# Expert tiles that start from the counts of six chunks, a second chunk in the score banks, and an order that ends W W N N

## The diff under test

- **Early tiles.** Of the 16 wide tiles five (`EARLY`) now come first and are listed by the counts of the first six chunks (`SEEN`): after six chunks at least five full tiles of 512 rows exist, however the tokens fall. `list_early` (VectorE, 15 instructions, behind chunk 6) makes owners and rows of these five and sets `s_early`. SP waits for `s_early` and for all weights' splits, loads five weights, waits for the scatters of chunks 0 to 5, and picks three tiles. TensorE goes from the chunk loop to the tiles with no wait for the list and no `keep_clock(8)`.
- **The rest.** The list of the other 18 tiles, `list_rest`, runs in three parts on VectorE after the second `low_c` of tiles 0, 1 and 2. SP waits for `s_where` within the third tile, before the first weights of tile 5, then loads the second weights of tile 4, and only then picks tile 5, for which it also waits for the fillers and for the scatters of chunks 6 and 7.
- **Fillers and results.** All nine filler writes are SP's, behind the first three picks; all eight result loads are SP's.
- **The second chunk.** Its first up half goes to the score banks (`hidden(1, 0)`), which are free until score 0; so it runs before chunk 0's down products, and its second half before score 0. The bias product goes to `dx` instead. The split of chunk 2 moves behind the eviction of chunk 0. ScalarE's eviction is cut in two (`evict_main`, `evict_part`).
- **Order.** The tiles end W W N N instead of W N W N.
- The last expert's weight split runs one chunk earlier, as do two stage loads; the input loads for the end come in tiles 5 to 8 instead of 2 to 5.

```diff
+SEEN = 6
+EARLY = -(-(TOPK * SEEN * TILE - EXP * (TILE - 1)) // TILE)
+WIDE, NARROW = 16 - EARLY, 7
+REST = WIDE + NARROW
+TILES = EARLY + REST
...
-ORDER = list(range(WIDE - NARROW))
-for n in range(NARROW):
+ORDER = list(range(REST, TILES)) + list(range(WIDE - NARROW))
+for n in range(NARROW - 2):
     ORDER += [WIDE - NARROW + n, WIDE + n]
+ORDER += [WIDE - 2, WIDE - 1, WIDE + NARROW - 2, WIDE + NARROW - 1]
...
-        bias_at = sc[SHARED:P, 3, RANK:RANK + SEQS]
+        bias_at = dx[SHARED:P, 0:SEQS]
+        sc_flat = sc[:, :, :].rearrange("p r n -> p (r n)")
...
+        def hidden(c, g):
+
+            return sc_flat if (c, g) == (1, 0) else hp[:, g, :]
...
-            sp.wait_ge(s_where, 1)
-            load_weights(0, 0, w1, s_w1)
-            load_weights(0, 1, w2, s_w2)
-            for i in range(1, NW):
+            sp.wait_ge(s_early, 1)
+            sp.wait_ge(s_ffn_lo, EXP)
+            for i in range(NW - 1):
                 load_weights(i, 0, w1, s_w1)
-            sp.wait_ge(s_fillout, 16 * (EXP + 1))
-            for c in range(CHUNKS):
+                load_weights(i, 1, w2, s_w2)
+            load_weights(NW - 1, 0, w1, s_w1)
+            for c in range(SEEN):
                 sp.wait_ge(s_spread[c], 16 * RPT * TOPK)
             for i in range(NPICK):
                 load_picked(sp, i)
-            load_weights(1, 1, w2, s_w2)
-            for i in range(TILES):
+            sp.wait_ge(s_filler, 2)
+            sp.dma_start(slots[FILL_UNIT * UNIT:(FILL_UNIT + 2) * UNIT, :].rearrange("(p r) w -> p (r w)", p=P),
+                         filler[:, :, :].rearrange("p r w -> p (r w)")).then_inc(s_fillout, 16)
+            write_fillers(sp, range(EXP))
+
+            def next_picked(i):
                 if i + NPICK < TILES:
+                    if i + NPICK == EARLY:
+                        sp.wait_ge(s_where, 1)
+                        sp.wait_ge(s_fillout, 16 * (EXP + 1))
+                        for c in range(SEEN, CHUNKS):
+                            sp.wait_ge(s_spread[c], 16 * RPT * TOPK)
                     sp.wait_ge(c_tin, i + 1)
                     sp.wait_ge(c_words, i + 1)
                     load_picked(sp, i + NPICK)
+
+            for i in range(TILES):
+                if i + NPICK != EARLY:
+                    next_picked(i)
                 if i + NW < TILES:
+                    if i + NW == EARLY:
+                        sp.wait_ge(s_where, 1)
                     sp.wait_ge(c_up, 2 * i + 2)
                     load_weights(i + NW, 0, w1, s_w1)
                 if i + NW - 1 < TILES:
                     wait(sp, c_down, i)
                     load_weights(i + NW - 1, 1, w2, s_w2)
+                if i + NPICK == EARLY:
+                    next_picked(i)
...
-            for g in range(0, GROUPS, 2):
+            for g in range(GROUPS):
                 load_results(sp, g)
...
             high_a(0, 1)
-            split_x(2)
+            gelu_a(1, 0)
+            high_a(1, 0)
             high_cexp(1)
...
-            evict_y(0)
-            act.wait_ge(s_fc_lo, 2)
+            evict_main(0)
+            split_x(2)
+            evict_part(0)
...
+            def list_early():
...
+                link(dve.tensor_reduce(wholes[:, :], whole[:, :, :], AX, ALU.add))
...
+                dve.tensor_scalar(where_i[:, REST:TILES], early_at[:, :], float(FILL_UNIT), float(UNIT),
+                                  ALU.min, ALU.mult).then_inc(s_early, 1)
...
+                if s == SEEN:
+                    dve.tensor_tensor(seen[:, :], run[:, :, 0], room[:, :], ALU.subtract)
                 if s == CHUNKS:
                     dve.tensor_copy(end_i[:, :], run[:, :, 0]).then_inc(s_end, 1)
-                low_ffn(s - 1)
+                if s < CHUNKS:
+                    low_ffn(s - 1)
+                if s + 1 == CHUNKS:
+                    low_ffn(s)
+                    list_early()
                 if s + 2 < CHUNKS:
                     split_x(s + 2)
                 if s < CHUNKS:
                     evict_y(s)
...
                 if i < TILES:
                     low_c(i, 1)
+                if i < 3:
+                    list_rest(i)
...
             up_a(0, 0)
-            up_a(0, 1)
             pe.wait_ge(s_load[6], 16)
             pe.wait_ge(s_hot, 1)
             pe.matmul(bias_at, cexp_bias[:, :], seq_hot[:, :], start=True, stop=True).then_inc(s_bias, 1)
+            up_a(0, 1)
+            up_a(1, 0)
             pe.wait_ge(s_fc_lo, 2)
             down_main(0, 0)
+            pe.wait_ge(s_biasc, 1)
             down_part(0, 0)
             down_main(0, 1)
             down_part(0, 1)
-            up_a(1, 0, [0])
+            up_a(1, 1)
...
                 score(s - 1)
-                if s == 1:
-                    up_a(1, 0, [1])
-                    up_a(1, 1)
-                    rank(0)
                 if s < CHUNKS:
                     down_main(s, 0)
+                    if s == 1:
+                        rank(0)
                     down_part(s, 0)
...
-            pe.wait_ge(s_where, 1)
-            keep_clock(8)
             turn_in(0)
```

More of the change, by code:

```diff
@@ L175, in build @@
         jump = sb("jump", [P, LISTS])
[L176 to L179, removed]
+        passed = sb("passed", [P, REST, LISTS])
+        skipped = sb("skipped", [P, REST, LISTS])
+        lists_past = sb("lists_past", [P, REST])
+        in_odd = sb("in_odd", [P, REST])
+        seen = sb("seen", [P, EXP])
+        whole = sb("whole", [P, EXP, MAXU // 2])
+        wholes = sb("wholes", [P, EXP])
+        wholes_upto = sb("wholes_upto", [P, EXP])
+        wholes_left = sb("wholes_left", [P, EXP])
+        taken_max = sb("taken_max", [P, EXP])
+        taken = sb("taken", [P, EXP])
+        early_off = sb("early_off", [P, EXP + 1])
+        early_jump = sb("early_jump", [P, EXP])
+        early_past = sb("early_past", [P, EARLY, EXP])
+        early_skip = sb("early_skip", [P, EARLY, EXP])
+        early_at = sb("early_at", [P, EARLY])
+        whole_at = sb("whole_at", [P, MAXU // 2])
+        rest_unit = sb("rest_unit", [P, EXP])
+        rest_units = sb("rest_units", [P, EXP])
+        rest_pairs = sb("rest_pairs", [P, EXP])
         owner_f = sb("owner_f", [P, TILES])
         owner_i = sb("owner_i", [P, TILES], I32)
-        where_f = sb("where_f", [P, TILES])
-        where_t = sb("where_t", [P, TILES])
-        where_o = sb("where_o", [P, TILES])
+        where_f = sb("where_f", [P, REST])
+        where_t = sb("where_t", [P, REST])
+        where_o = sb("where_o", [P, REST])
         where_i = sb("where_i", [P, TILES], I32)
@@ L302, in _ @@
                     load_cexp(s + 2)
+                if s == 3:
+                    load_stage(2)
                 if s == 4:
-                    load_stage(2)
-                if s == 5:
                     load_stage(3)
[L307 to L310, removed]
             def load_weights(i, which, dst, sems):
@@ L341, in _ @@
                     load_weights(i + NW - 1, 1, w2, s_w2)
-                if i >= 2 and i - 2 < XPARTS:
-                    part = slice((i - 2) * NEAR // XPARTS, (i - 1) * NEAR // XPARTS)
-                    sp.wait_ge(s_ffn_lo, EXP)
+                if i + NPICK == EARLY:
+                    next_picked(i)
+                if i >= EARLY and i - EARLY < XPARTS:
+                    k = i - EARLY
+                    part = slice(k * NEAR // XPARTS, (k + 1) * NEAR // XPARTS)
                     sp.dma_start(x_rows[:, part, :].rearrange("p j d -> p (j d)"),
@@ L502, in _ @@
                 if s < CHUNKS:
-                    evict_y(s)
-            write_fillers(act, range(EXP // 2, EXP))
+                    evict_main(s)
+                    evict_part(s)
             def gelu_c(i, g):
@@ L661, in _ @@
                     low_a(s + 1, 0)
-            link(dve.tensor_tensor(count[:, :], run[:, :, 0], room[:, :], ALU.subtract))
-            link(dve.tensor_tensor(over[:, :, :], count[:, :].unsqueeze(2).to_broadcast((P, EXP, MAXU)),
-                                   fill[:, :].unsqueeze(1).to_broadcast((P, EXP, MAXU)), ALU.is_gt))
-            dve.tensor_reduce(units[:, :], over[:, :, :], AX, ALU.add)
-            link(dve.tensor_reduce(pairs_of[:, :],
-                                   over[:, :, :].rearrange("p e (m two) -> p e m two", two=2)[:, :, :, 1],
-                                   AX, ALU.add))
@@ L758, in keep_clock, with up_a @@
                     pe.matmul(hp[:, 0, 0:TILE], ones_b[:, :], wide, start=True, stop=True)
-            def up_a(c, g, halves=range(GB)):
+            def up_a(c, g):
                 pe.wait_ge(a_xhi, c + 1)
-                wait(pe, a_lo, 2 * (c - 1) + g + 1)
-                for n in halves:
+                if (c, g) != (1, 0):
+                    wait(pe, a_lo, 2 * (c - 1) + g + 1)
+                for n in range(GB):
                     f = g * GB + n
```

151 lines of the change are left out of this document (95 added, 56 removed).

## The computation

```
# first network, per sequence b (expert weights by indices[b])
h = gelu(x @ fc1_w.T + fc1_b)                       # 128 -> 512
shared = h @ fc2_w.T + fc2_b                        # 512 -> 96
expert_x = h @ experts_w[indices].T + experts_b     # 512 -> 32
y = concat(shared, expert_x)                        # 128

# second network, per token
scores = y @ router_w.T                             # 8 experts
top_v, top_i = top_k(scores, 2)
routing_w = softmax(top_v)
for e in range(8):
    w_e = sum(where(top_i == e, routing_w, 0))
    out += gelu(y @ expert_w1[e].T) @ expert_w2[e].T * w_e
return x + out
```

## The kernel as it stood

| | us |
|---|---|
| time, median of 3 runs (lowest, highest) | 287.49 (286.69, 287.59) |
| profiled execution: its own time | 286.61 |
| profiled execution: span in the trace | 284.9 |
| busy: PE, PEld, DVE, ACT, POOL | 218.3, 172.0, 180.9, 160.1, 145.0 |
| scatters of the chunks (L389), 64, busy | 65.6 |
| scatters of the results (L397), 78, busy | 76.7 |

### Profiler output for the unedited kernel

The page is one execution under the profiler, slowest core; times in us unless marked ns, Lnnn a source line. Parts: engine busy times, 40 slices in busy tenths (PEclk is TensorE's granted clock), DMA queues, the critical chain, the costliest instruction groups (busy, mean ns, idle before and its releaser), DMA issues.

```text
span 284.9 us, 4353 instructions
## 1 busy us (share of the span) xinstructions
PE 218.3 (77%) x1096; PEld 172.0 (60%) x1096; DVE 180.9 (64%) x482; ACT 160.1 (56%) x231; POOL 145.0 (51%) x162
## 2 busy tenths in 40 slices
PE   6786999999997050077999999999999999981000
PEld 1564777777774010065888888888888888861000
DVE  3558388898876840017767777776776777761095
ACT  5748689899883200037777667766676568550000
POOL 3003717777777777200266666567565474466100
PEclk9997999999999557559999999999999999997555
DMA  4367404378211487255588996767877877411498
GB/s 149 92 222 250 123 12 121 103 227 243 77 48 57 149 314 292 69 182 185 197 275 308 322 330 248 262 239 247 312 277 256 306 246 275 151 38 37 161 387 335
DMA packets 27369, 57.88 MB, mean 203 GB/s; under 512 B 5288, under 2 KB 10416, under 8 KB 27346
## 3 DMA queue, kind: packets, MB, share of 16 engines
q1 hardware_dynamic: 20898, 45.43, 46.1%
q0 software_dynamic: 4544, 8.54, 9.4%
q10 hardware_dynamic: 1904, 3.65, 3.5%
HBM read 20.42 MB, written 13.97 MB: 121 GB/s over the span
## 4 chain that ended last, share of the span: by engine, by line
PE 50%; POOL 15%; DVE 11%; issue 10%; DMA 6%; ACT 5%; SPq 2%; POOLq 1%; DVEq 0%; ACTq 0%
PE hp L877 17%; PE dn L890 16%; POOL slots L389 14%; PE dn L779 4%; PE hp L769 4%; PE dx L792 3%; DVE hs L719 3%; PE dx L858 3%; PE sc L865 2%; ACT hs L513 2%; DVE x_rows L750 2%; DVE x_rows L749 2%; DMA ffn<-results 2%; PE sc L806 1%; DVE hs L552 1%
## 5 line engine op out<-in xcount | busy, mean ns | idle before, releaser
L397 POOL DMA_INDIRECT results<-y_rows,back x78 | 76.7, 983 | 72.3 <-DVE y_rows L731 52.9
L389 POOL DMA_INDIRECT slots<-y_rows,slot x64 | 65.6, 1025 | 46.8 <-issue 39.5
L877 PE MATMUL hp<-xs,w 128*128 128x512 f32 (+1 forms) x276 | 64.4, 369 | 4.2 <-DVE hs L719 2.7
L508 ACT ACTIVATE hp<-hp 128x1024 f32<-128x1024 f32 (+1 forms) x46 | 40.5, 881 | 42.5 <-PE hp L877 42.4
L890 PE MATMUL dn<-hs,w 128*128 128x512 f32 (+1 forms) x276 | 64.1, 368 | 0.0
L877 PEld LDWEIGHTS hp<-xs,w 128*128 128x128 f32 x276 | 47.7, 191 | 15.2 <-issue 4.2
L719 DVE TENSOR_TENSOR hs<-hp,hs 128x1024 fp32r<-128x1024 f32 (+1 forms) x46 | 48.6, 1056 | 7.7 <-ACT hs L513 7.6
L890 PEld LDWEIGHTS dn<-hs,w 128*128 128x128 f32 x276 | 45.7, 189 | 7.2
L513 ACT ACTIVATE hs<-hp 128x1024 fp32r<-128x1024 f32 (+1 forms) x46 | 41.3, 899 | 0.8
L779 PE MATMUL dn<-hs,fc 128*96 128x512 f32 x96 | 26.8, 417 | 5.0 <-DVE hs L552 5.0
L703 DVE TENSOR_TENSOR xs<-dx,xs 128x512 fp32r<-128x512 f32 (+1 forms) x23 | 14.0, 608 | 25.4 <-ACT xs L520 25.4
(11 more groups left out here) (110 smaller groups left out, 214.5 us busy)
## 6 DMA issues: line engine op xcount, KB each, us to landing
w<-ffn SPq DMA_DIRECT2D x46, 512.0 KB, 3.4
picked<-slots SPq DMA_DIRECT2D x16, 264.0 KB, 3.2
x_raw<-in_xT SPq DMA_DIRECT2D x8, 256.0 KB, 3.2
cexp_raw<-in_cexpT SPq DMA_DIRECT2D x32, 64.0 KB, 2.1
x_rows<-in_w1T SPq DMA_DIRECT2D x4, 512.0 KB, 4.8
x_rows<-in_w2T SPq DMA_DIRECT2D x4, 512.0 KB, 5.8
x_rows<-in_x SPq DMA_DIRECT2D x4, 512.0 KB, 6.0
ffn<-results SPq DMA_DIRECT2D x4, 512.0 KB, 8.1
```

Of the source, the lines that this page charges most:

```text
L389: pool.indirect_dma_start(out=slots, out_offset=bass.IndirectOffsetOnAxis(ap=slot[:, c, n:n + 1], axis=0), in_=y_rows[:, c, n // TOPK, :], ...
L397: pool.indirect_dma_start(out=results, out_offset=bass.IndirectOffsetOnAxis(ap=back[:, i, r:r + 1], axis=0), in_=rows[:, i % NROWS, r, :], ...
L508: act.activation(by_block(i, hp[:, g, :]), by_block(i, hp[:, g, :]), ACT.Gelu).then_inc(c_gelu, 1)
L877: mm = pe.matmul(hp[:, g, n * TILE:n * TILE + width], w1[:, i % NW, w, cols], xs[:, i % 2, v, 0:width], start=m == 0, stop=m == 2)
```

## A guess before measuring

TensorE bounds the tiles; second-chunk scoring, scatters ahead of the first tile and later tile work set the end. 286.61 − 20.9 + 1.6 + 3.1 + 1.5 − 0.8 = 271.1 profiled, 272.0 us median; own range 267 to 277, 8 in 10 within 264.5 to 278.5.

## Measured

Faster: a run takes 5.6% less time than it did.

| | before | changed |
|---|---|---|
| time, median (lowest to highest), first comparison | 287.09 us (284.85 to 287.59) | 271.08 us (268.68 to 272.07) |
| profiled execution: its own time, span | 286.61, 284.9 us | 268.68, 266.9 us |

The ratio is 0.9444, interval 0.9363 to 0.9526: 16.0 us less by the medians, 18.0 by the two traces. The forecast was 272.0, and 271.1 for the profiled execution.

A forecast was written before the change was run, and what follows sets the result against it.

The forecast's parts named there:

- Part 1: Second chunk's up products in the score banks: score 1 starts 5.1 us earlier, all reaching GpSimd; bounds 3.5 and 6.0.
- Part 2: Five tiles after six chunks: first turn at 100.2 instead of 121.06, 20.9 us earlier, SP's queue ending last; bounds 18 and 25.7.
- the 2.5 us: First pick cannot overtake the two weights issued just before it on the DMA ring: 2.5 us more, a gain of 18.4.
- Part 3: Late list inside tiles 0 to 2: VectorE delays cost 1.6 us, and TensorE waits 3.1 us for the sixth tile's pick.
- Their cover: Nine fillers on SP ahead of the fourth pick: costed at nothing, with 2 us of cover before its turn is due.
- The low clock behind that wait: Low TensorE clock after the wait for the sixth tile's pick: 1.5 us added, range 0 to 3.
- Part 4: End order W W N N: gain 0.8 us (−0.3 to 1.5); all result loads on SP: nothing, bounds −1 and 1.5.
- A: Rival: the late list is free, hidden in the first tiles' waits, sixth pick in time: 265.8 us; chance 0.18.
- B: Rival: SP's queue costs more, first, fourth and sixth picks each 2 us later: 278 us; chance 0.15.
- C: Rival: early tiles start no earlier than chunk 7's scatter allows: 281.6 us; chance 0.05.
- D: Rival: short waits keep TensorE's clock at 1.2 GHz through the tiles, slower than before: 304.5 us; chance 0.03.

The follow-up runs named there:

- e1: Kernel before with only the second chunk's first up half moved to the score banks and its bias product to dx: 280.8 us, ratio 0.9831.
- e4: Changed kernel with three weight loads instead of five ahead of the first picks on SP's queue: 270.32 us, ratio 0.9458.
- e7: Changed kernel with two late-list parts before the tiles, the third behind tile 0, three weights ahead of the picks, sixth pick before weights: 263.42 us, ratio 0.9229.
- e2: Changed kernel with SP issuing the sixth tile's pick right behind the late list, ahead of the weights of tiles 5 and 4: 266.57 us, ratio 0.9325.
- e3: Changed kernel with the whole late list run ahead of the first tile's split, instead of between tiles 0 to 2: 265.97 us, ratio 0.9305.
- a0: The changed kernel run again with no edit, in the second comparison: 270.8 us, ratio 0.9474; its profiled execution took 271.15.
- e5: Changed kernel with the end order back to W N W N and four of eight result loads back on ScalarE: 269.51 us, one execution.

## Looking back

### Why the prediction was right, point by point

**Part 1** said 5.1 and measured 5.6 at score 1 (35.15 to 29.54); alone it brought 6.0 in the span (e1), the upper bound, and 5.3 by the medians. The waits for the rank and the second half were put at 1.2; from score 0 (19.14) to score 1 are 10.4 us, 10.5 in the forecast, so most of the difference is score 0 itself, which stayed where it was instead of coming 0.3 later. That all of it reaches GpSimd did not hold to the end: its scatters start 6.02 us earlier at chunk 1 (42.07 to 36.05), 4.75 at the last of chunk 5 (94.37 to 89.62, 89.3 in the forecast). That cost nothing here, because SP's queue was later still.

**Part 2** said that SP's queue and not GpSimd ends last, first turn at 100.2. It came at 99.42. The steps that make it up missed in both directions: the list took 2.6 and not 3.0 and was out at 87.17 (88.4 forecast), the first weight followed 0.8 and not 1.38 behind it, but the first pick went out 1.4 behind the fifth weight instead of 0.8 and landed after 3.4 instead of 2.86. e4 showed that SP's queue was the limit and that the next one was close: with two weights fewer ahead the first turn comes 2.1 earlier, and SP then waits for chunk 5. Score 7 did wait, 4.10 against 3.8, and at no cost: chunk 7's scatters start at 101.07, behind chunk 6's. No run has the early tiles without the second chunk; beside e1 they are worth 15.6 us at the first turn (114.97 to 99.42).

The first pick lands after 3.25 to 3.73 us in the five traces with five weights ahead of it, after 2.8 and 2.9 in the two with three (e7, e4), after 2.86 with none just before it. That puts the cost of weights just ahead of it at 0.4 to 0.9 us. The Trainium skill, "DMA: Bandwidth & Descriptors", Queues, rings and completion order, says that a DMA engine takes the descriptors of one row in ring order. The trace agrees in the direction, and the 2.5 us that the prediction worked out from it as an estimate don't show; no run changed the order on the ring with nothing else.

**Part 3** named both costs and their order. VectorE's delays were put at 0.45 and 1.1 and measured 0.43 and 0.55 (tile 2's up products to tile 3's 6.90 us, tile 3's to tile 4's 7.03, where 6.48 is the length without a delay): the delay by the list's third part was the mis-sized term, since VectorE's gaps there hid some 2 us of it and not 1.5. The wait for the sixth pick was put at 3.1 and measured 2.72, 2.70, 2.76 and 2.80 in four traces. e2 showed that its cause is the place in SP's queue, e3 that it goes altogether with the list's place. The fillers cost nothing, as forecast (fourth pick issued at 110.09 against 111). Their cover, put at 2 us, was nearer 3: in e4 the tiles start 2.1 earlier, the fourth pick goes out 1.4 later, and its turn comes 0.6 late.

**The low clock behind that wait**, 1.5 us, came in two of the four traces (a0: 1.45; e4: 1.60 more to the next turn) and not in the other two (1.64 for six products). It is the largest part of the 2.4 us by which the forecast of 271.1 missed the profiled execution: the profile lies on the good side of a cost that comes and goes. The rest are small misses, 0.7 at the first turn, 0.6 on VectorE and 0.1 at the sixth pick, less 0.4 and 0.1 at the order and the end. The step was right as a price and wrong as a certainty. That the profiled execution of a0, 271.15, meets the forecast of 271.1 is luck in part: there the 1.0 us at the end, which no term held, stands in for these small misses. The forecast of the median, 272.0, was 0.9 too high in the first comparison and 1.2 in the second.

**Part 4** said 0.8 and measured 0.39 to 0.45, about half; eight scatters were to queue from the last wide tile's rows on, in the trace twelve do, from 231.60: the wide tile before it is in the queue as well. The loads were put at nothing, and e5 shows nothing.

**The rivals.** A, that the late list is free, didn't hold in the changed kernel. e3 shows that the list is free once it stands in the idle time ahead of the tiles, another place than A had in mind; the time there, 265.97, lies near A's 265.8. B didn't come about: the median landing of a pick is 3.6 us, the slowest 4.5. Nor did C: the first turn stands at 99.42 and chunk 7's last scatter at 110.00. D had its mechanism, a clock that falls after a wait, but at the first tile, as before, and for 1.5 us at the sixth turn, not through the stretch (1.00 from 110 to 230 us). The Trainium skill, "TensorE: Matmul & The Clock Gate", HAM oscillation, tells of bursts that each start at the low clock after a wait; the traces agree for the first tile (six products in 2.93 us) and, behind the sixth turn's wait, in two executions of four.

### What to carry to other kernels

Work that is moved off the critical path must be costed again where it lands: the late list cost 0 us ahead of the tiles, where its engine was idle, and 3.9 us between them, two thirds of that (2.6 by e2) because one DMA was queued behind two others that nobody needed yet, and 1.5 more in the executions in which the clock fell. On a queue that issues in program order put the transfer that is needed first ahead of the one whose wait ends first. Before a single profile is trusted, see whether a cost in it comes and goes: the one of the first comparison lay 2.4 us under its own median.

### What was not expected of the hardware

The same wait of TensorE, 2.70 and 2.72 us at the same place of the same kernel, once cost 1.45 us of lower clock (0.95 granted from 133 to 168 us) and once nothing (1.00). In the kernel before a wait of 2.72 us had cost it too. So the length of a wait alone doesn't say whether the clock falls; what else decides was not tried.
